# Four chained attention blocks on eight cores: an earlier start of TensorE and new orders of the steps

## The diff under test

On POOL the identity gets a semaphore of its own, `identity_ready`, and is made ahead of the other constants. PE waits at its start for the identity alone; it waits for the other constants and for DVE's padding memsets at its first scores. ACT raises the two `a_empty` semaphores before its warm-up and its DMA issues in place of after them. `cT` and `k` ask for their bank before they wait for their operands. A helper `idle_products` and a table `FILL` come in; the table is empty, so the helper emits nothing. Both sequences of `ORDER` and all of `TURNS` but its layout are new; the set of steps is the same. The diff, cut in `ORDER` and `TURNS` after their beginnings:

```diff
--- before.py
+++ after.py
 ORDER = [
-    "masks.0.0 cnorm.0.0 cscale.0.0 cT.0.0 xnorm.0.0 xscale.0.0 k.0.0 xT.0.0 km.0.0 q.0.0 km.0.1 S.0.0 "
-    "v.0.0 M.0.0 S.0.1 M.0.1 E.0.0 E.0.1 E.0.2 T.0.0 rows1.0.0 T.0.1 shift.C.0 E.0.3 S.0.2 T.0.2 kv1.1.0 "
-    "M.0.2 T.0.3 S.0.3 M.0.3 kvout.1.0 E.0.4 E.0.5 PV.0.0 E.0.6 gather.1.0 E.0.7 T.0.4 T.0.5 OTT.0.0 "
-    "T.0.6 T.0.7 PV.0.1 OTT.0.1 ONT.0.0 OUT.0.0 outnorm.0.0 xT.1.0 gather.1.1 xnorm.1.0 outscale.0.0 "
-    "q1.1.0 ckv.C.0 GK.1.0 GK.1.1 W.1.0 GV.1.0 GV.1.1 GA.1.0 ckv.C.1 ONT.1.0 OUT.1.0 cout.C.0 v3.3.0 "
-    "xT.S.0 qkv.S.0 sout.S.0 qkv.S.1 sout.S.1 v3.3.1 sin.S.0 qkv.S.2 qpT.S.0 sin.S.1 sout.S.2 kpT.S.0 "
...
+    "cnorm.0.0 rows1.0.0 cscale.0.0 cT.0.0 xnorm.0.0 xscale.0.0 k.0.0 xT.0.0 q.0.0 km.0.0 masks.0.0 S.0.0 "
+    "km.0.1 v.0.0 S.0.1 M.0.0 E.0.0 E.0.1 M.0.1 T.0.0 T.0.1 S.0.2 E.0.2 E.0.3 M.0.2 T.0.2 T.0.3 E.0.4 "
+    "S.0.3 E.0.5 PV.0.0 M.0.3 E.0.6 E.0.7 T.0.4 T.0.5 OTT.0.0 T.0.6 T.0.7 kv1.1.0 shift.C.0 PV.0.1 "
+    "kvout.1.0 OTT.0.1 ONT.0.0 gather.1.0 gather.1.1 OUT.0.0 outnorm.0.0 xT.1.0 xnorm.1.0 q1.1.0 "
+    "outscale.0.0 GK.1.0 GK.1.1 W.1.0 GV.1.0 ckv.C.0 ckv.C.1 cout.C.0 GV.1.1 GA.1.0 ONT.1.0 OUT.1.0 "
+    "v3.3.0 xT.S.0 qkv.S.0 qkv.S.1 sout.S.0 sout.S.1 v3.3.1 qkv.S.2 sin.S.0 qpT.S.0 sin.S.1 kpT.S.0 "
...
+    "masks.0.0 cnorm.0.0 cscale.0.0 cT.0.0 xnorm.0.0 xscale.0.0 k.0.0 km.0.0 xT.0.0 q.0.0 S.0.0 kv1.1.0 "
+    "M.0.0 E.0.0 v.0.0 E.0.1 S.0.1 M.0.1 T.0.0 E.0.2 T.0.1 km.0.1 S.0.2 M.0.2 E.0.3 T.0.2 T.0.3 E.0.4 "
+    "PV.0.0 S.0.3 M.0.3 E.0.5 T.0.4 rows1.0.0 E.0.6 E.0.7 kvout.1.0 T.0.5 OTT.0.0 T.0.6 T.0.7 PV.0.1 "
+    "OTT.0.1 ONT.0.0 OUT.0.0 gather.1.0 outnorm.0.0 xT.1.0 gather.1.1 xnorm.1.0 q1.1.0 GK.1.0 GK.1.1 "
+    "W.1.0 ckv.C.0 outscale.0.0 GV.1.0 GV.1.1 GA.1.0 ckv.C.1 ONT.1.0 OUT.1.0 xT.S.0 cout.C.0 qkv.S.0 "
...
 TURNS = {
     "sp": [
-        32, 40, 43, 26, 1, 9, 45, 47, 19, 100, 90, 11,
+        43, 37, 32, 30, 4, 14, 25, 8, 5, 34, 32, 47, 86, 59, 3, 4,
     ],
     "gp": [
-        2, 1, 3, 4, 6, 6, 40, 39, 44, 47, 41, 46, 3, 7, 44, 26, 12, 9, 15, 12, 7, 17, 7, 5, 3, 10, 3, 4,
+        1, 2, 4, 3, 8, 17, 38, 28, 41, 45, 38, 33, 4, 11, 49, 36, 7, 11, 20, 11, 5, 20, 9, 10, 4, 4, 2, 2,
     ],
...
+        4, 3, 1, 2, 2, 1, 1, 3, 1, 1, 8, 2, 1, 4, 3, 3, 2, 1, 1, 5, 3, 1, 1, 1, 2, 2, 1, 3, 5, 1, 2, 2, 1, 3, 1, 2,
...
+        10, 1, 1, 7, 5, 5, 3, 5, 6, 6, 7, 10, 12, 9, 10, 2, 2, 2, 6, 6, 2, 9, 22, 12, 5, 3, 8, 9, 9, 4, 7, 20, 8, 3,
...
+        4, 4, 3, 3, 1, 2, 1, 1, 3, 1, 2, 1, 1, 3, 5, 2, 1, 2, 1, 2, 4, 2, 1, 4, 4, 3, 4, 3, 1, 5, 3, 1, 1, 1, 2, 1,
...
+FILL = {}
@@ -305,6 +308,7 @@
         cols_in, rows_in, shape_in = sem("cols_in"), sem("rows_in"), sem("shape_in")
         consts = sem("consts")
         ones_ready = sem("ones_ready")
+        identity_ready = sem("identity_ready")
         a_full, d_full = sem2("a_full"), sem2("d_full")
         a_empty, d_empty = sem2("a_empty"), sem2("d_empty")
         ctx_loaded = sem2("ctx_loaded")
@@ -507,23 +511,25 @@
         def _(gp):
             gp.memset(ONEF[:, :], 1.0).then_inc(ones_ready, 1)
             gp.memset(ID[:, :], 0.0).then_inc(consts_begun, 1)
+            gp.wait_ge(consts_begun, 1)
+            gp.affine_select(out=ID[:, :], in_=ID[:, :], compare_op=ALU.not_equal, fill=1.0, base=0,
+                             pattern=[[-1, P]], channel_multiplier=1).then_inc(identity_ready, 1)
             gp.memset(CAUSAL[:, :], 0.0).then_inc(consts_begun, 1)
             gp.memset(HM[:, :], 1.0).then_inc(consts_begun, 1)
             gp.wait_ge(consts_begun, 3)
-            gp.affine_select(out=ID[:, :], in_=ID[:, :], compare_op=ALU.not_equal, fill=1.0, base=0,
-                             pattern=[[-1, P]], channel_multiplier=1).then_inc(consts_begun, 1)
             gp.affine_select(out=CAUSAL[:, :], in_=CAUSAL[:, :], compare_op=ALU.is_ge, fill=-BIG, base=0,
                              pattern=[[-1, P]], channel_multiplier=1).then_inc(consts, 1)
             gp.affine_select(out=HM[:, :], in_=HM[:, :], compare_op=ALU.is_ge, fill=0.0, base=0,
                              pattern=[[-HD, 8]], channel_multiplier=1).then_inc(consts_begun, 1)
-            gp.wait_ge(consts_begun, 5)
+            gp.wait_ge(identity_ready, 1)
+            gp.wait_ge(consts_begun, 4)
             gp.affine_select(out=HM[:, :], in_=HM[:, :], compare_op=ALU.is_gt, fill=0.0, base=HD,
                              pattern=[[HD, 8]], channel_multiplier=-1).then_inc(consts_begun, 1)
             gp.tensor_copy(IDB[:, :], ID[:, :]).then_inc(consts, 1)
             gp.memset(NHALF[:, :], -0.5).then_inc(consts, 1)
             for j, eps in enumerate(EPS_OF):
                 gp.memset(EPS[:, j:j + 1], eps)
-            gp.wait_ge(consts_begun, 6)
+            gp.wait_ge(consts_begun, 5)
             gp.tensor_tensor(HM4[:, :], HM[:, 0:4], HM[:, 4:8], ALU.add).then_inc(consts, 1)
             gp.wait_ge(consts, 4)
             sums = [0]
@@ -616,14 +622,14 @@
 
         @block.scalar
         def _(act):
+            for s in range(2):
+                act.sem_inc(a_empty[s], DEPTH)
             act.wait_ge(ones_ready, 1)
             act.activation(WARM[:, :], ONEF[:, :], ACT.Exp)
             act.dma_start(COLS[:, :], cols).then_inc(cols_in, 16)
             for name, part in (("k0", "k0"), ("q0", "q0"), ("v0", "v0"), ("o0", "0")):
                 at, width = offsets[name]
                 act.dma_start(W[:, at:at + width], wall[:, at:at + width]).then_inc(weights_in[part], 16)
-            for s in range(2):
-                act.sem_inc(a_empty[s], DEPTH)
 
             def shape_of(name, k):
                 return SHAPE[:, k, ROWS.index(name):ROWS.index(name) + 1]
@@ -968,8 +974,7 @@
 
         @block.tensor
         def _(pe):
-            pe.wait_ge(consts, 4)
-            pe.wait_ge(values_padded, 9)
+            pe.wait_ge(identity_ready, 1)
 
             def by_a(name, blk, i, s, k=1):
 
@@ -1003,6 +1008,11 @@
                 for k in range(len(lhs)):
                     ins = pe.matmul(out, lhs[k], rhs[k], start=(k == 0), stop=(k == len(lhs) - 1))
                 return ins
+
+            def idle_products(out, n):
+
+                for _ in range(n):
+                    pe.matmul(out[:, 0:P], ID[:, :], ID[:, :], start=True, stop=True)
 
             waited = set()
             for st in merged("pe"):
@@ -1015,10 +1025,14 @@
                         waited.add(part)
                 if st.name == "cT":
 
+                    b = bank_a(s, a)
+                    idle_products(b, FILL.get(("cT", s), 0))
                     pe.wait_ge(ctx_loaded[s], 16)
-                    b = bank_a(s, a)
                     for j in range(4):
                         if j == 2:
+                            if ("cT2", s) in FILL:
+                                pe.wait_ge(csquare_done[s], 1)
+                                idle_products(b[:, 2 * P:], FILL["cT2", s])
                             pe.wait_ge(cn_ready[s], 1)
                         src = CX[s][:, (j % 2) * P:(j % 2 + 1) * P] if j < 2 else CN[s][:, 0, (j % 2) * P:(j % 2 + 1) * P]
                         ins = pe.transpose(b[:, j * P:j * P + C], src, ID[0:C, 0:C])
@@ -1026,6 +1040,10 @@
                 if st.name == "xT":
 
                     if blk == "0":
+                        if ("xT", s) in FILL:
+                            spare = bank_a(s, a)
+                            pe.wait_ge(x_loaded[s], 16)
+                            idle_products(spare, FILL["xT", s])
                         pe.wait_ge(xn_ready[s], 1)
                         src = XN[s]
                     elif blk == "1":
@@ -1043,8 +1061,9 @@
                             ins = pe.transpose(b[:, k * T + t * P:k * T + (t + 1) * P], src[:, t, k * P:(k + 1) * P], ID[:, :])
                     ins.then_inc(a_full[s], 1)
                 if st.name == "k":
+                    b = bank_a(s, a)
+                    idle_products(b, FILL.get(("k", s), 0))
                     pe.wait_ge(context_turned[s], 1)
-                    b = bank_a(s, a)
                     for m in range(2):
                         ins = product(b[:, m * T:m * T + C], [WK0[:, k, m * P:(m + 1) * P] for k in range(2)],
                                       [CT[s][:, 2 + k, :] for k in range(2)])
@@ -1113,6 +1132,10 @@
                     ins.then_inc(a_full[s], 1)
                 if st.name == "S":
 
+                    if "consts" not in waited:
+                        pe.wait_ge(consts, 4)
+                        pe.wait_ge(values_padded, 9)
+                        waited.add("consts")
                     p, qt, half = units(blk)[i]
                     if blk == "3":
                         if qt == 0:
```

More of the change, by code:

```diff
@@ L151 @@
     "sp": [
-        32, 40, 43, 26, 1, 9, 45, 47, 19, 100, 90, 11,
+        43, 37, 32, 30, 4, 14, 25, 8, 5, 34, 32, 47, 86, 59, 3, 4,
     ],
     "gp": [
-        2, 1, 3, 4, 6, 6, 40, 39, 44, 47, 41, 46, 3, 7, 44, 26, 12, 9, 15, 12, 7, 17, 7, 5, 3, 10, 3, 4,
```

(4 more changed lines are left out.)

## The program it belongs to

```python
    def _L0_xattn_ref(query, context, context_mask, Wq, Wk, Wv, Wo, g_q, g_c, g_out):
        EPS = 1e-06
        N_HEADS = 16

        def rmsnorm(x, g):
            return x * jax.lax.rsqrt(jnp.mean(x * x, axis=-1, keepdims=True) + EPS) * g
        B, Tq, _ = query.shape
        Tc = context.shape[1]
        H = N_HEADS
        dm = Wq.shape[1]
        hd = dm // H
        scale = hd ** (-0.5)
        q_norm = rmsnorm(query, g_q)
        c_norm = rmsnorm(context, g_c)
        Q = (q_norm @ Wq).reshape(B, Tq, H, hd).transpose(0, 2, 1, 3)
        K = (c_norm @ Wk).reshape(B, Tc, H, hd).transpose(0, 2, 1, 3)
        V = (c_norm @ Wv).reshape(B, Tc, H, hd).transpose(0, 2, 1, 3)
        scores = jnp.einsum('bhqd,bhkd->bhqk', Q, K) * scale
        scores = jnp.where(context_mask[:, None, None, :], scores, -jnp.inf)
        attn = jax.nn.softmax(scores, axis=-1)
        attn = jnp.nan_to_num(attn, nan=0.0)
        out = jnp.einsum('bhqk,bhkd->bhqd', attn, V)
        out = out.transpose(0, 2, 1, 3).reshape(B, Tq, dm)
        out = out @ Wo
        return rmsnorm(query + out, g_out)

    def _L1_xattn_ref(x_tokens, ctx, ctx_index_per_token, gamma_q, gamma_kv, Wq, Wk, Wv, Wo):
        EPS_RMS = 1.1920929e-07
        EPS_DEN = 1e-06

        def rmsnorm(x, gamma):
            ms = jnp.mean(x * x, axis=-1, keepdims=True)
            return x * jax.lax.rsqrt(ms + EPS_RMS) * gamma
        B, T, D = x_tokens.shape
        K = ctx.shape[1]
        H = 16
        hd = D // H

        def split(x):
            return x.reshape(B, -1, H, hd).transpose(0, 2, 1, 3)
        q = split(rmsnorm(x_tokens, gamma_q) @ Wq.T)
        kn = rmsnorm(ctx, gamma_kv)
        k = split(kn @ Wk.T)
        v = split(kn @ Wv.T)
        ctx_pos = jnp.arange(K)[None, None, :]
        mask = (jnp.abs(ctx_pos - ctx_index_per_token[:, :, None]) <= 1)[:, None]
        scores = jnp.einsum('bhqd,bhkd->bhqk', q, k) / math.sqrt(hd)
        w = jnp.square(jax.nn.relu(scores))
        w = jnp.where(mask, w, 0.0)
        denom = jnp.maximum(w.sum(-1, keepdims=True), EPS_DEN)
        out = jnp.einsum('bhqk,bhkd->bhqd', w / denom, v)
        out = out.transpose(0, 2, 1, 3).reshape(B, T, D)
        return x_tokens + out @ Wo.T

    def _L2_xattn_ref(images, text, w_qkv, w_sa_out, g1, b1, wq, wk, wv, w_ca_out, g2, b2, w_ff1, b_ff1, w_ff2, b_ff2, g3, b3):
        D = 256
        H = 16
        KD = D // H
        FFN = 1024
        B = 4
        L_IMG = 128
        L_TXT = 256
        EPS = 1e-05

        def _ln(x, g, b):
            m = jnp.mean(x, axis=-1, keepdims=True)
            v = jnp.mean(jnp.square(x - m), axis=-1, keepdims=True)
            return (x - m) * jax.lax.rsqrt(v + EPS) * g + b

        def _attention(q, k, v, causal):
            scores = jnp.einsum('bhld,bhmd->bhlm', q, k) / np.sqrt(KD).astype(q.dtype)
            if causal:
                Lq = q.shape[2]
                mask = jnp.triu(jnp.ones((Lq, Lq), dtype=bool), k=1)
                scores = jnp.where(mask, -jnp.inf, scores)
            probs = jax.nn.softmax(scores, axis=-1)
            return jnp.einsum('bhlm,bhmd->bhld', probs, v)
        Bt, Lt, _ = text.shape
        Bi, Li, _ = images.shape
        qkv = text @ w_qkv.T
        q, k, v = jnp.split(qkv, 3, axis=-1)
        qh = q.reshape(Bt, H, Lt, KD)
        kh = k.reshape(Bt, H, Lt, KD)
        vh = v.reshape(Bt, H, Lt, KD)
        att = _attention(qh, kh, vh, causal=True)
        stage1 = att.transpose(0, 2, 1, 3).reshape(Bt, Lt, D) @ w_sa_out.T
        x = _ln(text + stage1, g1, b1)
        qc = (x @ wq.T).reshape(Bt, H, Lt, KD)
        kc = (images @ wk.T).reshape(Bi, H, Li, KD)
        vc = (images @ wv.T).reshape(Bi, H, Li, KD)
        attc = _attention(qc, kc, vc, causal=False)
        stage2 = attc.transpose(0, 2, 1, 3).reshape(Bt, Lt, D) @ w_ca_out.T
        y = _ln(x + stage2, g2, b2)
        h = jax.nn.relu(y @ w_ff1.T + b_ff1)
        ff = h @ w_ff2.T + b_ff2
        return _ln(y + ff, g3, b3)

    def _L3_xattn_ref(input_Q, input_K, input_V, W_Q, W_K, W_V, W_O):
        N_HEADS, D_MODEL, D_K, D_V = (16, 256, 64, 64)
        B, S = (2, 512)
        b = input_Q.shape[0]
        Q = (input_Q @ W_Q).reshape(b, -1, N_HEADS, D_K).transpose(0, 2, 1, 3)
        K = (input_K @ W_K).reshape(b, -1, N_HEADS, D_K).transpose(0, 2, 1, 3)
        V = (input_V @ W_V).reshape(b, -1, N_HEADS, D_V).transpose(0, 2, 1, 3)
        scores = jnp.einsum('bhqd,bhkd->bhqk', Q, K) / np.sqrt(D_K)
        attn = jax.nn.softmax(scores, axis=-1)
        context = jnp.einsum('bhqk,bhkd->bhqd', attn, V)
        context = context.transpose(0, 2, 1, 3).reshape(b, -1, N_HEADS * D_V)
        out = context @ W_O + input_Q
        mu = jnp.mean(out, axis=-1, keepdims=True)
        var = jnp.var(out, axis=-1, keepdims=True)
        return (out - mu) / jnp.sqrt(var + 1e-05)
    x = _L0_xattn_ref(x, ctx_1024, mask, *weights_0)
    x = _L1_xattn_ref(x, ctx_1024, index, *weights_1)
    x = _L2_xattn_ref(ctx_1024, x, *weights_2)
    x = _L3_xattn_ref(x, ctx_1024, ctx_1024, *weights_3)
    return x
```

## Baseline

| | before |
|---|---|
| median of 3 runs | 285.56 us (285.25 to 288.2) |
| profiled execution | 286.37 us, span of its slowest core 284.6 us |
| spans of the 8 cores | 277.3, 277.4, 278.3, 284.6, 277.5, 281.4, 278.4, 280.4 us |
| granted TensorE clock by core | 0.989, 0.998, 0.983, 0.981, 0.994, 0.977, 0.983, 0.991 |
| busy on the slowest core | PE 248.7, PEld 174.4, DVE 167.0, ACT 143.9, POOL 66.6 us |
| chain that ended last, by engine | PE 56%, DVE 12%, DMA 11%, ACT 8%, POOL 6%, SP's queue 4%, issue 3% |

### Its profile

How to read it: one execution, slowest core, us unless ns; L and a number is a source line. 1 busy time by engine, 2 the same in 40 slices (tenths; PEclk the granted TensorE clock), 3 DMA queues, 4 the chain that set the end, 5 groups by cost and what they waited for, 6 DMA issues and landing times.

```text
span 284.6 us, 4360 instructions; the slowest of 8 cores (277.3 to 284.6 us)
## 1 busy us (share of the span) xinstructions
PE 248.7 (87%) x1580; PEld 174.4 (61%) x1580; DVE 167.0 (59%) x334; ACT 143.9 (51%) x312; POOL 66.6 (23%) x97
## 2 busy tenths in 40 slices
PE   2389998878899999799776899999999999999992
PEld 1364665556374545457553454887878878878681
DVE  5057774598905688567454788620553458988125
ACT  4663898633332757588432587353033226685600
POOL 4240020523000200200507000230144015436503
PEclk9999999999999999799996999999999999999999
DMA  6699663261067754750022381000000000000001
GB/s 136 200 278 338 196 216 113 79 234 57 21 100 150 92 83 85 260 56 3 0 52 22 58 248 68 0 0 2 0 0 2 0 1 3 0 2 0 2 18 55
DMA packets 51819, 23.00 MB, mean 81 GB/s; under 512 B 44838, under 2 KB 48774, under 8 KB 50518
## 3 DMA queue, kind: packets, MB, share of 16 engines
q1 hardware_dynamic: 50502, 18.52, 26.6%
q0 software_dynamic: 576, 3.15, 3.3%
q10 hardware_dynamic: 720, 1.06, 1.6%
HBM read 18.06 MB, written 4.66 MB: 80 GB/s over the span
## 4 chain that ended last, share of the span: by engine, by line
PE 56%; DVE 12%; DMA 11%; ACT 8%; POOL 6%; SPq 4%; issue 3%; POOLq 0%; DVEq 0%; ACTq 0%
PE PA L1004 15%; PE PD L1004 11%; PE PA L1177 8%; DMA XN<-scratch 4%; PE PD L1153 3%; DMA X<-x 3%; PE PA L1185 3%; PE PD L1166 3%; PE PA L1207 3%; PE PD L1139 2%; DVE BN L950 2%; PE PA L1043 2%; DMA scratch<-WIDE 2%; POOL RSTD L541 2%; POOL VAR L537 2%
## 5 line engine op out<-in xcount | busy, mean ns | idle before, releaser
L860 DVE TENSOR_REDUCE NM<-PD 128x4 f32<-128x480 f32 (+2 forms) x72 | 44.7, 663 | 36.8 <-PE PD L1166 12.4
L864 DVE TENSOR_TENSOR PB<-PD,NM 128x480 f32<-128x480 f32 (+1 forms) x68 | 42.1, 662 | 0.0
L748 ACT ACTIVATE PB<-PB 128x480 f32<-128x480 f32 (+1 forms) x68 | 39.1, 612 | 4.2 <-DVE PB L864 4.1
L1177 PEld LDWEIGHTS PA<-ID,PB 128*120 128x120 f32 (+1 forms) x272 | 30.4, 141 | 14.8 <-issue 8.0
L1177 PE MATMUL PA<-ID,PB 128*120 128x128 f32 (+1 forms) x272 | 38.5, 281 | 1.1 <-ACT PB L748 0.5
L765 ACT ACTIVATE PT<-PA 120x512 f32<-120x512 f32 (+1 forms) x56 | 31.6, 596 | 11.6 <-PE PA L1177 11.2
L1004 PE MATMUL PA<-XT,W 128*128 128x256 f32 x144 | 33.4, 383 | 0.2
L1004 PEld LDWEIGHTS PA<-XT,W 128*128 128x128 f32 x144 | 26.6, 190 | 4.5 <-ACT XT L668 0.6
L537 POOL TENSOR_TENSOR VAR<-MV,EPS 128x2 f32<-128x2 f32 (+1 forms) x10 | 5.9, 586 | 98.7 <-DVE MV L952 98.7
L1004 PE MATMUL PD<-W,WIDE 128*128 128x256 f32 x128 | 28.7, 382 | 0.0
L1004 PEld LDWEIGHTS PD<-W,WIDE 128*128 128x128 f32 x128 | 23.9, 190 | 3.9 <-issue 0.8
(11 more groups left out here) (151 smaller groups left out, 369.2 us busy)
## 6 DMA issues: line engine op xcount, KB each, us to landing
W<-wall SPq DMA_DIRECT2D x9, 1024.0 KB, 11.8
scratch<-WIDE SPq DMA_DIRECT2D x12, 128.0 KB, 1.9
scratch<-WIDE SPq DMA_DIRECT2D x6, 240.0 KB, 3.0
W<-wall ACTq DMA_DIRECT2D x4, 256.0 KB, 8.7
ROW<-rows SPq DMA_DIRECT2D x1, 1024.0 KB, 17.0
OT<-scratch SPq DMA_DIRECT2D x16, 64.0 KB, 2.9
X<-x SPq DMA_DIRECT2D x2, 256.0 KB, 8.7
XN<-scratch SPq DMA_DIRECT2D x8, 64.0 KB, 3.4
```

Source lines behind the costliest of these rows:

```text
L748: act.activation(p, p, ACT.Exp).then_inc(exp_done[s], 1)
L860: done = own_later(dve.tensor_reduce(NM[s][:, (2 * i + e) % RING, 0:nh], tiles[e], AX.X, ALU.max, negate=True))
L864: dve.tensor_tensor(probs(s, blk, 2 * i + e)[:, 0:nh * n].rearrange("p (h n) -> p h n", h=nh), tiles[e], NM[s][:, (2 * i + e) % RING, 0:nh ...
L1177: ins = pe.transpose(b[0:n, j * P:(j + 1) * P], probs(s, blk, i)[:, j * n:(j + 1) * n], ID[:, :])
```

## Expected

The start was taken as bound by a load, not by TensorE; behind it TensorE is busy nine tenths of the time. 285.6 - 0.5 (start) - 1.0 (gaps) gave about 284 us, predicted 284.0 us, range 279.5 to 288.0 us.

## Timing with the edit

Run time went up by 1.3%.

The changed kernel took 290.14 us (median of 4 runs, 288.67 to 291.97), the kernel before beside it 286.29 us (4 runs, 285.25 to 288.2). The ratio is 1.0133 with a 95% interval of 1.0067 to 1.0199: slower by 1.3%, where 0.5% faster was forecast and 288.0 us was the upper end of the range.

A forecast was written before the change was run, and what follows sets the result against it.

The forecast's parts named there:

- TensorE's start on the identity alone and the early bank semaphores: Kernel start: up to 3 us of transposes come forward into time in which TensorE idles anyway; both worth 0.
- The start as a whole: Kernel start: with both query projections back to back, TensorE reaches the state of 22.3 us at about 21.8 us; -0.5 us.
- The shift: Start, ScalarE: slot 0's x scaled 1.4 us later (12.26 to 13.6 us), slot 1's 2.7 us earlier (17.59 to 14.9 us).
- Behind that the steps are the same: Behind the start, TensorE busy nine tenths: new orders win only parts of its gaps, some 10 us in all; -1 us.
- The other side: Reordered scratch transfers and layer norms leave TensorE one more gap, the clock falls again; about 289 us; slower by over 1%: 0.20.
- the 7 us reckoned with: Length of the further stretch of fallen clock, about 7 us, of which half is lost.
- The start was read from the slowest core: Kernel start: x lands only at 10.27 us, and slot 0's norm, turn and first projection hang on it.

## Looking back

### Why the prediction was wrong

The main cause of the slowdown is the new orders, in two places that the prediction had not priced: three short VectorE instructions that TensorE waits for now collide with GpSimd, and slot 0, the first of the core's two batch elements, enters block 1 later. With all old orders put back, and the new waits kept, the ratio was 1.0026 (0.9977 to 1.0075). The median core (the median over all cores of a kernel's executions, where the time is that of the slowest core) went from 279.4 to 285.2 us with the change; putting back the old order up to 80 us alone brought 2.1 us, and keeping GpSimd from running beside three of VectorE's layer-norm scalings brought another 2.6 us. With both the kernel took 286.15 us, ratio 1.0036 (0.9982 to 1.009), median core 280.5 us.

- *TensorE's start on the identity alone and the early bank semaphores are worth nothing.* Nothing measured speaks against it: with these and the old orders the ratio was 1.0026, with an interval that contains 1, and the median core 279.9 against 279.4 us.
- *The start as a whole gains 0.5 us.* The shift was read rightly: on core 0 slot 0's x is scaled 2.2 us later and slot 1's 2.2 us earlier, and TensorE has been busy for 11.89 instead of 11.22 us by 20 us. With only the old start put back, slot 0's output projection of block 0 came 1.15 us later on core 0, so up to there the new start gains about 1 us. It was wrong to carry this to the end: TensorE is full from 20 to 48 us, but block 1 behind it is paced by VectorE, which takes slot 0 first. What counts there is when slot 0 arrives, and with the new order of 20 to 48 us it arrives 2.4 us later, behind work of slot 1 and its own late key and value projection.
- *Behind that the steps are the same, so new orders can only win parts of TensorE's gaps, -1 us.* This is the step that failed; the orders behind 80 us cost 3.2 us on the median core. "The steps are the same" does not hold for their durations: three scalings of VectorE that TensorE waits for went from 0.69 us to 1.47, 1.74 and 1.47 us, since the new orders of GpSimd and VectorE put GpSimd work of the other slot beside them. Holding two of these GpSimd instructions back, with nothing else changed, made both scalings 0.69 us again, shortened TensorE's waits behind them from 1.36 and 1.34 to 0.30 and 0.56 us, and took 1.7 us off the median core; in the metric only 0.57 us of it shows, which is within its noise. The order of an engine that is idle for three quarters of the time was left out of the sum altogether. The Trainium skill states the mechanism, in "SBUF — State Buffer", section "Who interferes with whom": a VectorE instruction with two inputs in SBUF contends with a GpSimd instruction that reads SBUF, for which it gives the rule "*only the shared port pair causes contention, and it's an exclusive lock*". The trace agrees: VectorE's scaling, begun 0.06 us behind GpSimd's multiplication, ends 0.54 us behind the end of it, as if held for nearly all of it, and GpSimd's next addition, begun while VectorE still ran, took 1.59 instead of 1.27 us.
- *The other side: one more gap and another fall of the clock, 289 us.* This was nearest to what came, 290.14 us, but mostly by another mechanism. A new fall of the clock is there, about 3.4 us at 1.2 GHz and not the 7 us reckoned with, beginning between 60 and 71 us, on every core of every profile with the new order of 20 to 60 us and in none with the old one. TensorE's wait for VectorE at about 60 us was 2.88 us or more in all of the former and 1.41 to 2.12 us in the latter. What the fall costs was not isolated by a run. The changed kernel's trace gives an estimate: from the turn of slot 0's block 1 output at 67 to 69 us to the first scores of block S, waits for reloads left out, the four cores on which the fall began at 68 us or later took 20.8 to 21.0 us, core 0 with its fall at 60 us 20.2 us as before the change. So a late fall costs some 0.6 to 0.8 us there, and an early one nothing that can be seen.
- *The start was read from the slowest core.* That was core 3, on which x lands at 10.27 us and ScalarE waits for it. On five of the eight cores ScalarE did not wait for x at all, and that core's 284.6 us were 6 us above the median of the eight. The forecast was made for the slowest core too, and there 3.9 us of slowdown were measured beside 5.8 us on the median core.

Left open: how the 2 us of the order up to 80 us divide between the work of slot 1 that goes ahead, slot 0's late key and value projection, the longer waits for reloads and the fall of the clock; and the 0.6 us of the order behind it that the collisions do not explain. The median core of the kernel before was 279.4 us beside some of the runs and 280.15 us beside others, so differences under about 0.7 us say nothing, and the changed kernel itself was executed only 4 times.

### What to carry to other kernels

When orders of steps are changed, don't price an idle engine's order at zero: look for each short VectorE instruction that TensorE waits for, and see what GpSimd would now run at that moment. Where several streams share the engines, giving the second stream more of a full engine helps only if the stage behind takes the streams in that order; ask which stream that stage serves first and when it arrives. Judge such a change by the median of all cores beside the slowest one: two of the kernels here differed by 2 us on the median core and by nothing in the metric.

### What was not expected of the hardware

Two tensor_tensor instructions of VectorE and GpSimd on different tiles did not slow each other down evenly: 128x512 float32 took VectorE 0.69 us alone and 1.74 us beside GpSimd, whose own first instruction took 1.26 us beside it and 1.27 us alone. The one that had begun 0.06 us sooner lost nothing, the other lost 1.05 us of an overlap of 1.20 us.
